# Unread constant products on TensorE in the loops of three attentions

### What does this kernel compute?

```python
x = x + tanh(g_xattn[0]) * L0_xattn(layernorm(x), ctx)   # 16 heads, rms-normed q and k, output projection
x = x + tanh(g_ffn[0])   * L0_ffn(layernorm(x))          # 8 low-rank experts
x = x + tanh(g_xattn[1]) * L1_xattn(layernorm(x), ctx)   # one head, no projections
x = x + tanh(g_ffn[1])   * L1_ffn(layernorm(x))          # experts and a shared one
x = x + tanh(g_xattn[2]) * L2_xattn(layernorm(x), ctx)   # 16 heads, projection, a layer norm of the result
x = x + tanh(g_ffn[2])   * L2_ffn(layernorm(x))          # Hadamard transform, gated MLP
x = x + tanh(g_xattn[3]) * L3_xattn(layernorm(x), ctx)   # 32 heads of 8, rms-normed q and k
x = x + tanh(g_ffn[3])   * L3_ffn(layernorm(x))          # 32 experts in groups, a shared one
# an attention: softmax(q k^T * scale) v, heads side by side
```

### Which lines change?

A function `filler(bank, n)` issues n products of the Hadamard constant with itself, read as bf16: 128 rows, 128 weight columns, 256 moving columns. The result goes to the first 256 columns of a PSUM bank whose content is no longer needed, and the next real product there overwrites it. The first attention issues 8 before each output projection (and waits once for the DMA that brings the constant), the third 14 before each output projection, the fourth 2 before each of the four score groups of a tile.

```diff
+            had16 = L("had").bitcast(BF16)
+
+            def filler(bank, n):
+
+                for _ in range(n):
+                    mm(ps[:, bank, 0:2 * P], had16[:, 0:P], had16)
@@ first attention
                 t = s - 3
                 if 0 <= t:
+                    if t == 0:
+                        pe.wait_ge(s_late, 16)
+                    filler(6, 8)
                     out_projection(a, t, 7, E("wo0"))
@@ third attention
                 t = s - 2
                 if t >= 0:
+                    filler(4 + t % 2, 14)
                     out_projection(a, t, 6 + t % 2, L("wo2"))
@@ fourth attention
                     for j in range(4):
                         if t >= 1:
                             pe.wait_ge(a["p_ready"], 4 * (t - 1) + j + 1)
+                        filler(j, 2)
                         g = slice(32 * j, 32 * j + 32)
```

### Where does the old version spend its time?

The page is one execution under the profiler, slowest core; times in us unless marked ns, Lnnn a source line. Parts: engine busy times, 40 slices in busy tenths (PEclk is TensorE's granted clock), DMA queues, the critical chain, the costliest instruction groups (busy, mean ns, idle before and its releaser), DMA issues.

```text
span 993.1 us, 15628 instructions
## 1 busy us (share of the span) xinstructions
PE 832.1 (84%) x5472; PEld 636.7 (64%) x5472; DVE 589.7 (59%) x1303; ACT 388.7 (39%) x754; POOL 233.4 (24%) x343
## 2 busy tenths in 40 slices
PE   5976666869899999999968754699675999989997
PEld 4665553546577777777745543588564997656664
DVE  4765433475256667666666678433785224378886
ACT  2542211125533333333352111233336321389995
POOL 5101042034422222222221022221420002024440
PEclk9965556968999999999976555699885555999999
DMA  9400000001011111111010000011000000001111
GB/s 366 136 1 1 1 1 1 0 1 33 1 49 36 43 48 48 48 48 47 21 49 22 1 1 0 1 32 32 1 1 2 2 3 22 0 12 43 42 32 42
DMA packets 10762, 31.46 MB, mean 32 GB/s; under 512 B 1432, under 2 KB 2608, under 8 KB 10104
## 3 DMA queue, kind: packets, MB, share of 16 engines
q1 hardware_dynamic: 10568, 29.72, 9.3%
q0 software_dynamic: 144, 1.05, 0.3%
HBM read 29.71 MB, written 1.05 MB: 31 GB/s over the span
## 4 chain that ended last, share of the span: by engine, by line
PE 58%; DVE 21%; ACT 12%; issue 6%; POOL 2%; DMA 1%; ACTq 1%; DVEq 0%; POOLq 0%
PE ps L473 55%; ACT act_s L1230 3%; ACT kpair_r L961 3%; DVE x L1342 3%; DVE st L1345 2%; DVE xn L1258 2%; DVE probs L1377 1%; DVE probs L1618 1%; DVE mx L1376 1%; ACT kpair L1186 1%; DMA x<-x_dram 1%; PE ps L487 1%; PE ps L516 1%; POOL mid_t L390 1%; ACT vpair L961 1%
## 5 line engine op out<-in xcount | busy, mean ns | idle before, releaser
L473 PE MATMUL ps<-qT_r,probs_r 128*128 128x512 f32 x640 | 185.2, 394 | 4.2 <-DVEq L1348 3.1
L473 PEld LDWEIGHTS ps<-qT_r,probs_r 128*128 128x128 f32 x640 | 120.9, 189 | 30.7 <-issue 3.2
L347 POOL TENSOR_SCALAR ve<-mv 128x1 f32<-128x1 f32 x72 | 18.8, 262 | 347.2 <-DVE mv L1346 271.9
L473 PE MATMUL ps<-probs_r 128*128 128x512 f32 x224 | 91.1, 447 | 2.2 <-DVE hid_h_r L1441 2.2
L1057 ACT ACTIVATE act_s<-ps 128x512 f32<-128x512 f32 x72 | 43.0, 598 | 121.8 <-PE ps L473 121.8
L1549 DVE TENSOR_TENSOR mid_t<-act_s,ps 128x512 f32<-128x512 f32 x56 | 38.5, 687 | 75.3 <-ACT act_s L1057 75.3
L473 PE MATMUL ps<-xn_r,probs_r 128*128 128x512 f32 x224 | 69.0, 389 | 0.0
L473 PE MATMUL ps<-kpair_r,probs_r 128*128 128x512 f32 x192 | 65.0, 447 | 1.4 <-DVE kpair_r L1751 1.3
L473 PE MATMUL ps<-late,hid_h 128*128 128x256 f32 x160 | 47.1, 442 | 19.7 <-ACT hid_h L961 19.7
L961 ACT ACTIVATE probs_r<-hid_h 128x512 fp32r<-128x512 f32 x56 | 35.5, 633 | 66.8 <-DVE hid_h L1557 66.8
L369 POOL TENSOR_TENSOR probs_r<-wring,probs_r 128x512 fp32r<-128x512 f32 x28 | 36.4, 1300 | 103.8 <-ACT probs_r L961 103.6
(11 more groups left out here) (255 smaller groups left out, 1721.2 us busy)
## 6 DMA issues: line engine op xcount, KB each, us to landing
wring<-w_dram SPq DMA_DIRECT2D x28, 384.0 KB, 3.1
wring<-w_dram SPq DMA_DIRECT2D x24, 256.0 KB, 2.6
late<-late_dram SPq DMA_DIRECT2D x1, 5243.0 KB, 27.2
rows<-rows_dram SPq DMA_DIRECT2D x1, 1316.5 KB, 13.4
ctxT<-ctxT_dram SPq DMA_DIRECT2D x2, 512.0 KB, 8.5
x<-x_dram POOLq DMA_DIRECT2D x1, 1024.0 KB, 8.2
ctx<-ctx_dram SPq DMA_DIRECT2D x1, 1024.0 KB
out_dram<-x SPq DMA_DIRECT2D x8, 128.0 KB, 1.9
```

What stands on the lines that cost most here:

```text
L473: return pe.matmul(o, lhsT, rhs, start=start, stop=stop, skip_group_check=True)
```

### What were the times without the change?

| what | value |
|---|---|
| time, median of 3 | 994.73 us (991.58 to 995.76) |
| span of the profiled execution | 993.1 us |
| PE busy | 832.1 us (84%) |
| PEld busy | 636.7 us (64%) |
| DVE busy | 589.7 us (59%) |
| ACT busy | 388.7 us (39%) |
| chain that ended last, by engine | PE 58%, DVE 21%, ACT 12%, issue 6% |

### What was expected?

The prediction took TensorE at its lower clock (0.50) to hold back all three loops, with the fourth never waiting. From 994.7 us it took 6 (first loop), 4 (third) and 14 (fourth): 971 us, range 948 to 1006 us.

### Faster or slower?

The edit cost 2.2% of the run time.

| | before | after |
|---|---|---|
| time, median | 993.15 us (990.66 to 995.76) | 1014.41 us (1011.32 to 1014.84) |
| ratio to before | | 1.0216 (95% interval 1.018 to 1.0253) |
| span of the profiled execution | 993.1 us | 1012.8 us |
| fourth loop, first product to last | 64.6 us | 89.9 us |

A forecast was written before the change was run, and what follows sets the result against it.

The forecast's parts named there:

- the clock of the fourth loop: Fourth attention: eight fillers a step lift the clock in 70% of eight steps; 50 us instead of 65, counted as 14.
- halved a step: Fourth attention: a step with its eight fillers takes 9.7 us at the low clock, 4.85 us at the high one.
- what a filler costs where nothing waits: Fourth attention, where TensorE never waits: about 0.19 us a filler at the low clock, 1.55 us a step on the path.
- The way to the other side: Fourth loop's clock stays at 0.50: its 64 fillers cost 12.4 us, time about 1004 us; chance of slower 0.25.
- First and third loop: Clock up in about half of the steps speeds the output projections: 6 us gained in the first, 4 us in the third.
- They delay nothing: First and third attention: fillers of 1.6 and 2.7 us fit into TensorE waits of 2.48 and 4.45 us.

### Why was the prediction wrong?

It forecast 971 us, 2.3% faster. The kernel became 2.2% slower, 1014.4 us, and beyond the range, which ended at 1006 us.

**The main cause** is the loop of the fourth attention. It grew from 64.6 to 89.9 us, 25 us, and its clock stayed at 0.50 in every window. With its fillers alone taken out of the changed kernel the loop was back at 64.6 us and the kernel took 987.8 us against 990.8 us before. TensorE never waits in that loop, so every filler lies on the path: a step, which is the work of one tile, went from 8.12 to 11.25 us.

**The step that failed first: the clock of the fourth loop.** The forecast took 14 us from this loop. I assumed that 0.4 us of full-height work in every 1.5 us would lift the clock in 70% of the steps, and nothing in the rows bore that out. Measured: in none. Even four times as many fillers, 8 before each group and 1.8 of every 3.2 us, left the clock at 0.50, and the loop took 131 us. Only when the same 32 fillers a tile stood in one piece or in two did it rise to 1.00, and the loop took 78.0 and 79.9 us. So it was not the amount. The scores, 64 columns over 32 rows, keep TensorE busy in 5.00 of 5 us but at the low clock. The Trainium skill (TensorE: Matmul & The Clock Gate, "What's actually happening") says that the clock is throttled by default and activity releases it. The trace agrees only if activity isn't read as the busy column: the fourth loop is busy 5.00 of 5 us at 0.50.

Nor would the high clock have halved a step, as I counted (4.85 us for 9.7). With 32 fillers a tile in one piece the scores at 1.00 took 2.67 us instead of 4.66 and the value products 2.05 instead of 3.61, which is more than half of each.

**The term that was mis-sized: what a filler costs where nothing waits.** I counted 0.19 us each, 1.55 us a step. It was 3.1 us a step. Two parts are shown:

- Streaming is 0.213 us each, 1.7 us a step. With two fillers a group confined to the 32 rows of that group, the step grew by just this, from 8.12 to 9.84 us.
- The cuts between the score groups are the rest. Before, 24 scores took 1.15 us within the run of 96; fenced in by full-height fillers they take 1.39 us from their start to the next filler's, and a pair of fillers 0.54 us instead of 0.43. With 8 full-height fillers in one piece a step grew by 1.8 us, with the same 8 in four pairs by 3.1 us: 1.3 us a step, 10 us in the loop, for the cutting.

The Trainium skill (TensorE: Matmul & The Clock Gate, "The mechanism" under packing small matmuls) says that a weight load overlaps with running products only where the row groups differ, though it also has loads into a background weight buffer run ahead. At the borders between groups the traces agree with the first: a filler over the 32 rows of the next group starts before the last three scores of the group ahead of it, and the full-height filler shows no such overlap. Within a piece of eight full-height fillers they don't: the weight load of the next filler (0.15 us) runs beside the filler before it, in the same rows, and each costs only its 0.213 us of streaming. What else fills the 1.3 us at the borders is not shown. My estimate of 0.19 us came from that very run of overlapping products, so it was low for products that can't overlap.

**The way to the other side was named but priced too low.** Its mechanism, the fourth clock staying at 0.50, is what happened. I gave it 1004 us with 12.4 us for the 64 fillers; they cost 25 us.

**First and third loop.** I forecast 6 and 4 us of gain. Measured on the traces: 1.4 us in the first (66.07 to 64.64 us between its first and last output projection; 1.3 to 2.0 us by the other traces without these fillers) and 0.3 us in the third. The clock did rise, and where it did the output projection behind a filler fell from 2.08 to 1.13 us, as forecast. But it could give little more than that: in the third loop the chain from one output projection to the next is otherwise VectorE's and ScalarE's work, and the step at the high clock that began with a projection of 1.13 us took 9.71 us, where it had been 10.65 us with one of 2.08 us.

"They delay nothing" holds only in the middle of the two loops, where the wait of 2.48 us shrank to 0.77 us in the first and the wait of 4.45 us to 1.34 us in the third. In the last three steps of the first loop the waits are shorter than the fillers, and the output projection starts 1.0 to 1.4 us later behind its transposes than before. At the ends of the third there is no wait, or one of 0.47 us. Timeline of the changed kernel at the two ends of the third loop:

```profile
540.68 1.93 PE L473 MATMUL ps<-vpair,probs 128*64 128x34 f32 x32
542.54 3.17 PE L473 MATMUL ps<-late 128*128 128x256 bf16 x14
545.50 1.25 PE L473 MATMUL ps<-late,hid_h 128*128 128x256 f32 x4
...
603.24 0.41 PE L550 MATMUL ps<-early,mid_t 128*128 128x128 f32 x2 [3.50 <-DVE mid_t L1350]
603.48 2.73 PE L473 MATMUL ps<-late 128*128 128x256 bf16 x14
606.01 1.70 PE L473 MATMUL ps<-late,hid_h 128*128 128x256 f32 x4
```

The same two places before the change:

```profile
545.12 1.93 PE L473 MATMUL ps<-vpair,probs 128*64 128x34 f32 x32
547.11 2.08 PE L473 MATMUL ps<-late,hid_h 128*128 128x256 f32 x4
...
608.01 0.66 PE L543 MATMUL ps<-early,mid_t 128*128 128x128 f32 x2 [3.00 <-DVE mid_t L1338]
609.14 2.07 PE L473 MATMUL ps<-late,hid_h 128*128 128x256 f32 x4 [0.47 <-ACT hid_h L961]
```

The first output projection now starts 4.82 us after the value products begin instead of 1.99 us (2.8 us later), the last 2.77 us after its transposes instead of 1.13 us (1.6 us later). What the high clock gives in the middle pays for that and little more.

**Open.** The 3.0 us (0.44%) that the fillers of the first and third loop gain together are clear of noise, but only about 1.6 to 2.4 us of them are found in those loops. The stretch between the two loops took 395.7 to 399.1 us in eight traces with the same instructions there, so one trace of each can't place the rest. The clock of the fourth loop rests on one trace for each arrangement of the fillers, though on seven or eight steps within each, and whether the length of the filler pieces or that of the runs of scores between them decides is not shown.

### What carries over to other kernels?

A filler is free only in a wait that the trace shows at that very step, first and last steps of the pipeline included; ahead of work that doesn't wait it costs its full streaming, and between small products that overlap across row groups it also costs the overlap. If the aim is the clock, look at the granted clock and not at the busy share, and put full-height work in one long piece: 32 fillers in one piece lifted the clock, the same 32 in four pieces did not. Then price the piece against what it gives back: here a step wholly at the high clock, 8.2 us with its fillers, was no shorter than the 8.1 us at the low clock without them.

### What did the runs show of the hardware?

- TensorE can be busy without a pause for over 60 us and stay at the low level (granted clock 0.50, 1.2 GHz): the scores over 32 rows and value products of 18 columns in the fourth loop. Before them it had waited 5.6 us.
- Full-height bf16 products of 256 columns in pieces of 1.8 us, with 1.4 us of 32-row products between them and 3.5 us of narrow value products a step, did not lift the clock in a loop of 131 us. In pieces of 16 (3.57 us for the first of them, at the low clock) and of 32 they did, to 1.00.
- Once high, the clock held through 2.7 us of 32-row scores and fell behind the value products in most steps: with two pieces a tile, the piece behind the value products took 3.54 us and the one between the scores 1.92 us.
- A full-height product between groups of 32-row products cost 1.3 us a step of four groups beyond its own streaming; a 32-row one in the rows of the next group cost nothing beyond it.
